# Shifted-window window attention on eight cores: variance sums on four 64x64 tiles, scores on eight 32x64 tiles, new orders

**Trace summary.** The page is one execution under the profiler, slowest core; times in us unless marked ns, Lnnn a source line. Parts: engine busy times, 40 slices in busy tenths (PEclk is TensorE's granted clock), DMA queues, the critical chain, the costliest instruction groups (busy, mean ns, idle before and its releaser), DMA issues.

```text
span 732.5 us, 26586 instructions; the slowest of 8 cores (729.2 to 732.5 us)
## 1 busy us (share of the span) xinstructions
PE 700.2 (96%) x10326; PEld 478.4 (65%) x10326; DVE 551.4 (75%) x984; ACT 590.3 (81%) x907; POOL 449.7 (61%) x457
## 2 busy tenths in 40 slices
PE   3989899999999999999999999999999999999986
PEld 1567576766766766766776677667667666666642
DVE  2368878787788788787888887878877887887731
ACT  2335678898898897898898988989978888887884
POOL 2247566667657667766667677676666676576530
PEclk9959889999999999999999999999999999999997
DMA  8430000001001000001000000000010010011010
GB/s 173 117 71 15 15 16 30 15 17 41 23 27 39 26 23 28 18 20 30 16 17 30 16 27 23 16 30 16 17 43 24 24 43 27 25 35 36 24 46 25
DMA packets 19853, 23.95 MB, mean 33 GB/s; under 512 B 5656, under 2 KB 18901, under 8 KB 19605
## 3 DMA queue, kind: packets, MB, share of 16 engines
q1 hardware_dynamic: 19291, 21.80, 11.0%
q10 hardware_dynamic: 442, 0.46, 0.2%
HBM read 5.65 MB, written 2.60 MB: 11 GB/s over the span
## 4 chain that ended last, share of the span: by engine, by line
PE 92%; issue 3%; DVE 2%; DMA 1%; POOL 1%; ACT 1%; ACTq 0%; DVEq 0%; POOLq 0%
PE psum L1026 17%; PE psum L1013 15%; PE psum L1043 10%; PE psum L952 9%; PE psum L999 5%; PE psum L1098 5%; PE psum L1058 5%; PE psum L983 5%; PE psum L1087 5%; PE psum L1112 4%; PE psum L1077 4%; PE psum L962 2%; PE psum L1102 2%; DMA idx<-in_L_conv_rel_index 1%; DVE S L756 1%
## 5 line engine op out<-in xcount | busy, mean ns | idle before, releaser
L417 POOL TENSOR_TENSOR S<-S,mx 98x588 f32<-98x588 f32 x192 | 229.4, 1195 | 142.2 <-DVE mx L770 142.0
L584 ACT ACTIVATE E<-psum 113x588 f32<-113x588 f32 x192 | 126.7, 660 | 72.1 <-PE psum L1026 71.3
L1026 PEld LDWEIGHTS psum<-consts,S 98*113 98x113 f32 x1152 | 134.8, 180 | 70.8 <-issue 70.7
L756 DVE TENSOR_TENSOR S<-psum,bias 98x588 f32<-98x588 f32 x192 | 143.2, 767 | 48.1 <-PE psum L1013 47.6
L1026 PE MATMUL psum<-consts,S 98*113 98x98 f32 x1152 | 152.0, 269 | 1.0 <-DVE Qbd L792 0.8
L770 DVE TENSOR_REDUCE mx<-S 98x12 f32<-98x588 f32 x192 | 141.6, 758 | 1.7
L1013 PE MATMUL psum<-Kbd,Qbd 64*98 64x147 f32 x1536 | 134.8, 301 | 1.3 <-DVE S L756 0.8
L1013 PEld LDWEIGHTS psum<-Kbd,Qbd 64*98 64x98 f32 x1536 | 100.8, 163 | 50.7 <-issue 47.4
L400 POOL TENSOR_TENSOR Kbd<-KT,consts 128x588 f32<-128x588 f32 x96 | 112.4, 1171 | 0.0
L429 POOL TENSOR_TENSOR xn<-X,rs 113x343 f32<-113x343 f32 (+3 forms) x112 | 62.9, 587 | 65.9 <-issue 37.5
L822 DVE TENSOR_TENSOR oT<-psum,rsum 96x392 f32<-96x392 f32 x96 | 53.6, 560 | 51.4 <-DMA rsum<-inverse 51.1
(11 more groups left out here) (78 smaller groups left out, 845.9 us busy)
## 6 DMA issues: line engine op xcount, KB each, us to landing
rsum<-inverse SPq DMA_DIRECT2D x96, 122.5 KB, 2.2
out<-X SPq DMA_DIRECT2D x32, 73.5 KB, 1.8
bias<-bias SPq DMA_DIRECT2D x15, 112.5 KB
X<-in_x SPq DMA_DIRECT2D x2, 686.0 KB, 8.1
weights<-in_weights SPq DMA_DIRECT2D x1, 1278.0 KB, 10.0
X<-in_x SPq DMA_DIRECT2D x4, 171.5 KB, 7.0
X<-in_x SPq DMA_DIRECT2D x2, 343.0 KB, 8.5
weights<-in_weights SPq DMA_DIRECT2D x1, 639.0 KB, 7.9
```

The source lines that it names most:

```text
L417: pool.tensor_tensor(s, s, m, ALU.subtract).then_inc(sub_done[half][wh], 1)
L584: act.activation(e, s, ACT.Exp).then_inc(exp_done[half][wh], 1)
L756: dve.tensor_tensor(strided(S[:, b, w, 0, 0, 0:1], [[KEYS, 2], [2 * KEYS, 2 * HP], [1, N]]), strided(home(f"scores{half}{wh}")[0:MQ, 0, 0: ...
L1026: last = pe.transpose(to[0:M2, n // 4, 128 * (n % 4):128 * (n % 4) + MQ], strided(S[:, j.mod(2), w, h, 0, 0:1], [[1, M2]]), ident[0:MQ, 0:MQ])
```

**Old kernel.**

| | us |
|---|---|
| median of 3 runs | 733.98 |
| lowest, highest | 733.48, 734.29 |
| the profiled execution, span of the slowest core | 732.5 |
| spans of the eight cores | 729.2 to 732.5 |
| TensorE busy (matmul) | 700.2 (96%) |
| ScalarE busy | 590.3 (81%) |
| VectorE busy | 551.4 (75%) |
| GpSimd busy | 449.7 (61%) |
| TensorE's share of the chain of waits that ended last | 92% |

**Computes.**

```
def block(x):
    y = layernorm(x)                          # over the 48 channels
    if shifted: y = roll(y, (-3, -3))
    q, k, v = split(windows(y) @ qkv_w + qkv_b)      # 6 heads of 8, 49 tokens
    a = (q * 8**-0.5) @ k.T + bias[rel_index] + mask # 49 x 49 a head
    o = softmax(a) @ v
    o = unwindow(o @ proj_w + proj_b)
    if shifted: o = roll(o, (3, 3))
    x = x + o
    return x + gelu(layernorm(x) @ w1 + b1) @ w2 + b2   # 48 -> 192 -> 48
```

**Change tried.** The variance sums become two halves of 196 tokens. The squares of the second half are exchanged between the two images' partitions by two DMAs of SyncE, so that four products on 64x64 tiles give the same sums. The scores take plain queries `Q` and eight products of 24 contracted rows each (tiles of 32 rows by 64 columns), which write four banks; the two windows of a call now lie at partitions 0 and 64, the images side by side. The turns have 113 rows instead of 98. The bias tables and masks follow that layout, the addition of the mean to `down` is its own call, and `HOME`, the orders of all engines and the `freed` waits are set anew.

```diff
-        HOME = dict(attend0=2, attend1=4, center=3, down=7, project=3, qk=0, scores00=3, scores01=6,
-                    scores10=4, scores11=5, turn00=5, turn01=0, turn10=0, turn11=6, up=1, upc=0, value=2,
-                    var1=6, var2=5)
+        HOME = dict(scores00=3, scores01=4, scores10=4, scores11=4,
+                    turn00=0, turn01=5, turn10=3, turn11=0,
+                    attend0=3, attend1=2, center=2, down=4, project=3,
+                    qk=0, up=0, upc=2, value=7, var1=5, var2=0)
...
+            def exchange(j, squares, crossed, done, taken, landed):
+                sp.wait_ge(done, gv(j, 1, 1))
+                if not j.before(1):
+                    sp.wait_ge(taken, gv(j, 1, 0))
+                for r in (0, HI):
+                    sp.dma_start(crossed[r:r + C], squares[HI - r:HI - r + C, HT:TOK]).then_inc(landed, 16)
...
-                act.activation(va[:, :], src[0:R, 0, 0:TOK], ACT.Ln, bias=eps[:, 0:1], scale=1.0 / C)\
+                act.activation(va[:, :].rearrange("p (a n) -> p a n", a=2), src[0:R, 0:2, 0:HT], ACT.Ln, bias=eps[:, 0:1], scale=1.0 / C)\
...
-                e = strided(E[:, j.mod(2), w, 0, 0, 0:1], [[MQ, 2 * HP], [1, MQ]])
-                s = strided(home(f"turn{half}{wh}")[0:M2, 0, 0:1], [[128, 2 * HP], [1, MQ]])
+                e = strided(E[:, j.mod(2), w, 0, 0, 0:1], [[N, 2 * HP], [2 * HP * N, 2], [1, N]])
+                s = strided(home(f"turn{half}{wh}")[0:M2, 0, 0:1], [[128, 2 * HP], [HI, 2], [1, N]])
...
-                q = strided(home("qk")[0:RQ, 0, HT:HT + 1], [[512, 2], [N, J], [1, N]])
-                for i in range(2):
-                    to = strided(Qbd[:, j.mod(4), 0, i, 0:1], [[J * MQ + (1 - 2 * i) * N, 2], [MQ, J], [1, N]])
-                    last = dve.tensor_scalar(to, q, cols[0:RQ, j.t, BQ:BQ + 1], imask[:, i:i + 1],
-                                             ALU.add, ALU.mult)
-                last.then_inc(q_done, 1)
+                to = strided(Q[:, j.mod(4), 0, 0:1], [[HT, 2], [1, HT]])
+                dve.tensor_scalar(to, home("qk")[0:RQ, 0:2, HT:TOK], cols[0:RQ, j.t, BQ:BQ + 1], float(D) ** -0.5,
+                                  ALU.add, ALU.mult).then_inc(q_done, 1)
...
-            def summed(to, x):
-                return mm(to[0:R, 0, 0:TOK], ones[:, 0:R], x, start=True, stop=True)
+            def summed(to, squares, crossed):
+                for k, x in enumerate((squares[:, 0:HT], crossed)):
+                    for i in range(2):
+                        r, n = HI * (i ^ k), HI if i == 0 else C + 1
+                        last = mm(to[HI * i:HI * i + n, k, 0:HT], ones[r:r + C, 0:n], x[r:r + C], start=True, stop=True)
+                return last
...
-                        r = HI * hh
-                        last = mm(to[0:MQ, hh, WN * kk:WN * (kk + 1)].rearrange("p (h n) -> p h n", n=N),
-                                  strided(Qbd[r:r + HI, j.mod(4), w, 0, 0:1], [[1, MQ]]),
-                                  strided(Kbd[r:r + HI, j.mod(2), wh, half, 0, kk, 0:1], [[2 * N, HP], [1, N]]),
-                                  start=True, stop=True)
+                        for i in range(2):
+                            r = HI * hh + 32 * (i ^ wh)
+                            last = mm(to[HI * kk:HI * kk + n, 2 * i + hh, 0:WN].rearrange("p (h n) -> p h n", n=N),
+                                      strided(Q[r:r + HC, j.mod(4), w, 0:1], [[1, n]]),
+                                      strided(Kbd[r:r + HC, j.mod(2), wh, half, 0, kk, 0:1], [[2 * N, HP], [1, N]]),
+                                      start=True, stop=True)
...
-                    last = pe.transpose(to[0:M2, n // 4, 128 * (n % 4):128 * (n % 4) + MQ],
-                                        strided(S[:, j.mod(2), w, h, 0, 0:1], [[1, M2]]), ident[0:MQ, 0:MQ])
+                    last = pe.transpose(to[0:M2, n // 4, 128 * (n % 4):128 * (n % 4) + M2],
+                                        strided(S[:, j.mod(2), 2 * wh + half, h, i, 0, 0:1], [[1, M2]]), ident[0:M2, 0:M2])
...
```

More of the change, by code:

```diff
@@ L149, in build @@
         BASE = (0, 4, 5)
-        bias = sb("bias", [MQ, 9, 2, 2, WN])
-        S = sb("S", [MQ, 2, P, HP, 2, KEYS])
+        bias = sb("bias", [M2, 9, 2, 2, WN])
+        S = sb("S", [M2, 2, J, HP, 2, 2, KEYS])
         V = sb("V", [M2, 4, P, HP, 2, VW])
         Kbd = sb("Kbd", [RQ, 2, 2, 2, HP, 2, N])
-        Qbd = sb("Qbd", [RQ, 4, P, 2, N])
+        Q = sb("Q", [RQ, 4, P, N])
         xn1 = sb("xn1", [R, P, KEYS])
@@ L162, in build @@
         sq1 = sb("sq1", [R, TOK])
+        sx1 = sb("sx1", [R, HT])
         va1 = sb("va1", [R, TOK])
@@ L239, in build @@
         fc2_mm, x2_done = sem("fc2_mm"), sem("x2_done")
+        exchanged1, exchanged2 = sem("exchanged1"), sem("exchanged2")
         SETS = ((0,), (1, 2))
[L242 to L246, removed]
+        FOLD, BIASES = ((7, 0), (3, 0), (3, 320)), (1, 4, 4)
+        SPREAD, GATHER, CLEARED = (0, 1, 3, 4, 0), (3, 4), 2
         KEPT = (3, 6, 7)
         LOAD = ((0, 1), (1, 2), (2, 4), (4, 8))
-        LINED = [(xn1[:], 0.0), (strided(S[:, 0, 0, 0, 0, N:N + 1], [[KEYS, 2 * P * HP * 2], [1, KEYS - N]]), 0.0),
-                 (rsum[:], 0.0)]
+        LINED = [(xn1[:], 0.0), (strided(S[:, 0, 0, 0, 0, 0, N:N + 1], [[KEYS, 2 * P * HP * 2], [1, KEYS - N]]), 0.0),
+                 (rsum[:], 0.0)] + [(bias[32:HI, BASE[t], 0], 0.0) for t in range(NPH)]
         STAGES = 9
@@ L276, in load_bias @@
         def load_bias(eng, t):
-            for r in (0, N):
+            for r in (0, HI):
                 for hh in range(2):
                     h = HEADS * t + HP * hh
-                    eng.dma_start(bias[r:r + N, BASE[t], hh, 0, :].rearrange("p (h m) -> p h m", m=N),
+                    eng.dma_start(bias[r:r + N, BASE[t], 0, hh, :].rearrange("p (h m) -> p h m", m=N),
                                   gat[h:h + HP].rearrange("h (n m) -> n h m", m=N)).then_inc(bias_in[t], 16)
@@ L288, in copy_bias @@
                 at, kk = divmod(k, 2)
-                eng.dma_start(bias[:, BASE[t] + at, :, kk, :], bias[:, BASE[t], :, 0, :])\
-                   .then_inc(bias_copied[t][k // 4], 16)
+                eng.dma_start(bias[:, BASE[t] + at, kk], bias[:, BASE[t], 0]).then_inc(bias_copied[t][k // 4], 16)
         block = ctx.enter_context(nc.Block())
@@ L338, in _, with first_bias, later_biases @@
             spread_table()
[L339 to L348, removed]
+            def first_bias():
+                sp.wait_ge(spread_out, 16 * WIN)
+                sp.wait_ge(lined, len(LINED))
+                load_bias(sp, 0)
+                copy_bias(sp, 0, range(1, 4))
+                load_x(0, 3)
+                copy_bias(sp, 0, range(4, 8))
+                for part in range(len(LOAD)):
+                    load_x(1, part)
+            def later_biases():
+                sp.wait_ge(gat_out, 16 * len(PART))
+                load_bias(sp, 2)
+                load_bias(sp, 1)
             def wrap_rows(t, pair):
@@ L372, in finished, with exchange1, exchange2 @@
                     wrap_rows(j.t, j.pair)
-            def iteration(s0, s1, s2, s3, s4, s5, s6, s7, s8):
-                if s4:
[L376 to L382, removed]
+            def exchange(j, squares, crossed, done, taken, landed):
+                sp.wait_ge(done, gv(j, 1, 1))
+                if not j.before(1):
+                    sp.wait_ge(taken, gv(j, 1, 0))
+                for r in (0, HI):
+                    sp.dma_start(crossed[r:r + C], squares[HI - r:HI - r + C, HT:TOK]).then_inc(landed, 16)
+            def exchange1(j):
+                exchange(j, sq1, sx1, sq1_done, var1_mm, exchanged1)
+            def exchange2(j):
+                exchange(j, sq2, sx2, sq2_done, var2_mm, exchanged2)
+            def iteration(s0, s1, s2, s3, s4, s5, s6, s7, s8):
+                if s0:
+                    exchange1(s0)
+                if s8:
+                    finished(s8)
+                if s5:
+                    exchange2(s5)
+                if s4:
+                    shift_sums(s4, 0)
+                    shift_sums(s4, 1)
+            sweep(iteration, {12: lambda: copy_bias(sp, 1, range(1, 2)), **{12 + k: (lambda k=k: copy_bias(sp, 2, range(k, k + 1))) for k in range(1, 8)},
+                              1: first_bias, 4: store_tables, 6: later_biases})
             sp.wait_ge(stored, 2 * 16 * STEPS)
@@ L450, in iteration @@
             def iteration(s0, s1, s2, s3, s4, s5, s6, s7, s8):
[L451 to L457, removed]
                 if s3:
                     less_maximum(s3, 1, 0)
+                if s5:
+                    normal2(s5)
                 if s2:
                     spread_k(s2, 0)
+                    spread_k(s2, 1)
                 if s3:
-                    less_maximum(s3, 0, 0)
-                if s5:
-                    normal2(s5)
+                    less_maximum(s3, 1, 1)
+                if s2:
+                    less_maximum(s2, 0, 0)
+                if s0:
```

(126 more changed lines are left out.)

117 lines of the change are left out of this document (39 added, 78 removed).

**Forecast.** TensorE was taken to bound the kernel: 13.25 - 0.9 - 0.66 + 0.36, near 12.05 us a block, plus 0.4 of waits, 12.45; 0.8 less over 48 blocks saves 38 us, giving 696 us, range 676 to 716.

**After the run.** The kernel now needs 11.0% more time.

The changed kernel takes 814.63 us (median of 4 runs, 812.04 to 820.76), against 734.13 us (733.48 to 737.38) for the kernel before in the same comparison. The ratio is 1.1097, with a 95% interval of 1.1046 to 1.1149: 11% slower, where 5% faster was predicted.

A forecast was written before the change was run, and what follows sets the result against it.

The forecast's parts named there:

- with the start and the drain unchanged: Before and after the 48 steady blocks: the change was taken to leave their time as it was, all 38 us saved in the blocks.
- The removal: TensorE work per block: 0.9 and 0.66 us taken away, 0.36 us added, from 13.25 to near 12.05 us.
- Scores: Four scores calls a block on TensorE: each from 0.55 to 0.30 to 0.35 us, 0.9 us a block less.
- Variance: Two variance calls a block on TensorE: each from 0.66 to about 0.33 us, 0.66 us a block less.
- Turns: Turns on TensorE, 113 moving columns instead of 98: 0.09 us more per six, 0.36 us a block more.
- The waits: TensorE's waits on shared score bank 4 and the exchanges, with ScalarE nearly as loaded: 0.4 us a block added.
- The strongest way to the other side: Shared banks make matmul, addition, turn and exponential a ring of 13.5 us a block, 746 us; slower by over 0.2% had 0.08.

**Why the prediction was wrong.**

The prediction said 696 us (676 to 716): TensorE bounds each of 48 passes, its work falls from 13.25 to 12.05 us a pass, 0.4 us of waits come back, and the start and the drain stay unchanged. The kernel took 814.63 us, against 734.13.

**The step that failed: "with the start and the drain unchanged".** The main cause of the measured outcome is the start. In the profiled executions 65.3 of the 82.2 us that were lost lie ahead of the first step's `up_c` (a product of the MLP, which starts at 80.8 us before, at 146.1 after), and 43.6 of those 65.3 come from exchanges of squares that stand too late in their queue, nearly all of it in one wait of 45.1 us. The new variance sum needs DMAs between its squares and its product. SyncE issues those of the second step in program order, behind the seven copies that build the bias tables and the loads of the input. TensorE then stood idle for 45.1 us, because every stage of the second step hangs on its variance. Runs showed both parts. With the first six exchanges issued from ScalarE's queue, and nothing else changed, the product started at 102.5 us and the kernel took 769.52 us. With both variances put back to one product without an exchange it started at 100.4 us and the kernel took 769.69 us. That is still 33 us above the kernel before (736.57 us in that comparison): the late exchange is the largest cause, and not the only one.

**What made the queue so slow.** Before, the seven copies took 6.1 us to issue; with the new layout of 113 partitions they took 26.5 us, and the traffic ran at 24 GB/s with a DMA share of 0.07, one engine of 16. Splitting each copy into 112 partitions and 1 brought the issues down to 9.9 us, TensorE's wait to 14.2 us and the kernel to 786.69 us, so of the 45.1 us some 31 are the slow copies and 14 the place behind the bias and input traffic, however fast it is. The Trainium skill, "DMA: Bandwidth & Descriptors", section "Why a DMA increments its semaphore by 16 and not by 1", says that a DMA issued from SyncE or ScalarE is dealt to the largest number of engines, 16 at most, that divides the slowest dimension of both its sides, and names 127 partitions as a case of one engine. By that rule, 113, a prime, gives one engine and 112 gives sixteen; the trace agrees, with 23 GB/s in the window from 30 to 40 us against 166 GB/s with the copies split, where the window also holds loads of the input. The diff showed `bias` going from 98 to 113 partitions; the prediction read it as a matter of the additions only. With the copies split and the exchanges on ScalarE's queue the kernel took 771.95 us, about as with the exchanges moved alone (769.52 us), so the slow copies cost time only through what stood behind them.

**The other 20 us of the start stay open.** With the exchanges on ScalarE's queue the first step's `up_c` still started 21.7 us later than before, and without any exchange 19.6 us later, so this rest isn't the exchange's. It comes with the rest of the change (scores, banks, tables, orders), and with a longer stretch at half clock. The changed kernel's slowest core had the granted clock at 0.5 (1.2 of 2.4 GHz) from 36 to 124 us, and twice more for 7 and 14 us before 162 us; the kernel before had it from 38 to 55 us and for 10 us from 86 us on. With the exchanges on ScalarE's queue it was at 0.5 from 34 to 94 us, so the fall doesn't hang on the long idle stretch: it came there too, where TensorE had been busy for 9.7 of the 10 us from 20 to 30. Which of these has what share was not separated.

**The removal was near its sum, and its terms were mis-sized.** Scores: predicted 0.9 us a pass, with a call at 0.30 to 0.35; a call takes 0.43 (0.55 to 0.68 before), four of them 1.72 instead of 2.43 us, so 0.7. Variance: predicted 0.66, measured 1.33 - 0.82 = 0.5. Turns: 0.36 us were to be added for 113 columns instead of 98; three turns take 1.80 us, 0.60 each, against 0.59 before, so nothing was added. Together about 1.2 us, as forecast, but by errors that cancel. TensorE's unbroken work fell less: with half of each bias addition left out it is 12.75 us a pass with one variance split and one whole (0.49 and 0.75 us from start to start, 0.82 with both split), so some 12.3 us with both split, where 12.05 was forecast. Of what is missing to 1.2 us, 0.2 is `up`, which takes 0.86 us in the new order where it took 0.66.

**The waits were too small.** Predicted 0.4 us a pass; they filled what the shorter products had left and more. The 14 passes from 398 to 588 us have a median of 13.48 us, 1.2 us above the 12.3 us of unbroken work; the same passes of the kernel before have 13.24 us. Two things make the waits:
- Shared score banks, 0.53 us. All four score calls write bank 4, so a call waits for the addition, 0.78 us, of the one before. In the kernel with split copies and a whole second variance, leaving out half of each addition took the undisturbed pass from 13.28 to 12.75 us and the kernel from 777.42 to 755.41 us. The Trainium skill, "TensorEngine Tiling (Array Packing)", section "Gotcha 1: PSUM Pressure", says that different row tiles write to different banks and cannot access one bank at the same time. The kernel is laid out so, and a call takes four of eight banks where two had done; no run here puts two row tiles of a scores call into one bank.
- The exchange of the second variance. TensorE waits for an exchange in about a third of the passes, 0.2 to 1.7 us each, 11.1 us in all between 140 and 780 us; from 200 us on it is always this one. It isn't what holds the pass alone: with split copies and the second variance whole again, which removes it and adds about 0.4 us of work, an undisturbed pass took 13.28 us, and the median of those 14 passes fell from 13.61 to 13.43 us.

The strongest way to the other side was named as this ring of shared banks, at 13.5 us a pass and 746 us. Its first part, products that wait for additions, is real, and a pass came close to its 13.5 us. But additions explain 0.53 us of a pass and exchanges a part that this way to the other side did not hold, so that nearness is in part luck; and 13.5 us a pass makes 746 us, not 814.63.

**The 18 us between the first and the last `up_c`.** Two passes take 18.62 and 19.58 us in the changed kernel's slowest core, where the passes with the table masks took 14.57 and 14.15 before: 9.5 us. There VectorE adds three masks in one stretch of 4.83 us, TensorE waits 3.6 us for the normalized attention output, and the clock is at 0.5 from 350 to 367 us. Another 3.8 us are the 14 passes from 398 to 588 us. And 5.5 us are the last three passes, 36.9 us after 31.4 before, in which TensorE waits 2.00 and 3.60 us for exchanges; in the runs without the second variance's exchange these waits are gone. The rest cancels. The masks' share is read from the trace alone and was not tried.

**What to carry to other kernels.**

A change that puts a DMA into a dependence chain has to be followed in the queue that issues it, from the first step on: what stands ahead of it there, not only how long it takes. Before a tile's partition count changes, look at every DMA that touches it: here 113 partitions in place of 98 brought the bulk copies down to 24 GB/s, and everything issued behind them in that queue waited. And products that are made shorter by taking more PSUM banks gain only where the reader of the banks is fast enough; count the reader's time into the ring.

**What the runs showed of the hardware.**

- SyncE's queue was held up by slow copies that moved 24 GB/s, a DMA share of 0.07: the first two copies of 129.8 KB issue in 0.73 and 1.11 us, the third takes 5.40 us, and a load of the input behind them 6.09 us. The exchange behind all of them, 36.8 KB, took 10.1 us to land at the start, against a median of 1.9 us. Exchanges issued from ScalarE's queue at the same time, beside the same slow copies, landed in 1.8 to 4.8 us.
- Turns of 113 rows by 113 columns take no longer than turns of 98 columns of moving data: 0.60 us for six, against 0.59.
- Eight scores products on eight 32x64 tiles take 0.43 us for 16 records of 147 columns, where four on two tiles took 0.55: the saving is 22%, not half.
- A lower clock went with the long passes of the masks. On seven of the changed kernel's cores the clock was at 0.5 for 14 to 17 us in or just behind them, and the four passes from the first long one on took 61.7 to 65.6 us; on the eighth the clock stayed at 1.0 and they took 57.1 us. On the eight cores of the kernel before they took 54.3 to 55.4 us, and none had such a stretch between 100 and 700 us.
